# Staged loads, elementwise work moved from GpSimd and ScalarE to VectorE, and a new order of steps in an attention and channel-mix block

### Which function is being tuned?

```python
mod = (_silu(c) @ wmod).reshape(16, 6, 1, -1)
sa, ca, ga, sb, cb, gb = (mod[:, 0], mod[:, 1], mod[:, 2], mod[:, 3], mod[:, 4], mod[:, 5])
ga = (2 * (ga >= 0) - 1) * jnp.maximum(jnp.abs(ga), 0.25)        # gb likewise
h = _layernorm(x) * (1 + ca) + sa
x = x + ga * attention(h, in_proj_weight, out_proj_weight)       # causal, softmax over keys
h = _layernorm(x) * (1 + cb) + sb
h_prev = h shifted by one token, with a zero first
hr = mu_r * h + (1.0 - mu_r) * h_prev
hk = mu_k * h + (1.0 - mu_k) * h_prev
r = jax.nn.sigmoid(hr @ W_r.T)
x = x + gb * (r * (jnp.square(jax.nn.relu(hk @ W_k.T)) @ W_v.T))
```

### Which lines change?

SyncE waits, ahead of certain loads, until an earlier load has landed: the two weights of Q and K wait for the first x tile; x tile 1 and the weight of V wait for the first modulation weights; x tiles 2 and 3 wait for the weight of Q; the second modulation weights and the late weights wait for the weight of V. The first modulation weights (mod1_w) go from ScalarE's queue to SyncE's, the small tensor the other way, and the first x tile is issued ahead of both. VectorE takes the differences of chunks 0 and 1 and the final additions of chunks 0 to 2 from GpSimd, and the late norms (norm2) from ScalarE. There are 23 zero products in place of 14, and the order of the steps is new.

```diff
--- before.py
+++ after.py
@@ -22,9 +22,8 @@
 SCORE_STEPS = (3, 7)
 PT_PAIRS = 10
 BANKS = 8
-DVE_MIX = (2, 3, 4)
 NORMS = STAGES + len(CHUNKS)
-NORMS_ON_ACT = tuple(range(2, NORMS))
+NORMS_ON_ACT = (2, 3)
 QUARTER = P // 4
 HP = P // 2
 SCALE = 1.0 / D ** 0.5
@@ -56,26 +55,25 @@
 
 
 SCHEDULE = """
-load 4; load 8; load 0; silu; fill 1 0; mod 0; stats1 0 0; norm1 0 0; warm 0-1; mod_t 0; stats1 0 1; warm 2-6; load 7;
-norm1 0 1; warm 7; stats1 1 0; warm 8; xn_t 0 0; load 1; warm 9; load 2; warm 10; proj 0 1 0; xn_t 0 1; norm1 1 0;
-load 6; fill 0 0; proj 0 0 0; proj 0 1 1; xn_t 1 0; load 3; stack 0 1 0; stats1 1 1; fill 1 1; load 9; proj 0 0 1;
-proj 1 1 0; values 0 1; proj 1 0 0; max 0 0-1; stack 0 0 0; norm1 1 1; stack 0 1 1; max 0 2; stack 0 0 1; load 10;
-values 1 0; max 0 3-4; gate; max 0 5-6; xn_t 1 1; stack 1 1 1; fill 0 1; max 0 7; max 1 0-1; proj 1 1 1; max 1 2;
-mask 0 0; warm 11; max 1 3; stack 1 0 0; values 1 1; max 1 4; max_t 0; max 1 5-7; load 11; proj 1 0 1; mod 1; warm 12;
-max 1 8-10; values 0 0; stack 1 1 0; max 1 11; score 0 0 0; max 1 12-13; score 0 0 1; warm 13; mask 0 1; stack 1 0 1;
-max 1 14; load 12; score 0 0 2; mask 1 0; max 1 15; fold 0; mask 1 1; score 0 1 0; max 2 0; score 0 1 1; max 2 1;
-max_t 1; max 2 2-3; score 0 1 2; load 13; pv 0 0 0-1; max 2 4-5; score 1 0 0; max 2 6; pv 0 1 0; score 1 0 1-2;
-max 2 7; pv 0 1 1; max 3 0; score 1 0 3-4; max 3 1; score 1 0 5; head_t 0 0; score 1 0 6; max 3 2; gate_load;
-score 1 1 0; head_t 0 1; max 3 3-4; max_t 2; pv 1 0 0; max 3 5-7; pv 1 0 1; score 1 1 1; max 3 8; mask 2 0;
-score 1 1 2; mod_t 1; score 1 1 3; max 3 9; score 1 1 4; attn_t 0; max 3 10; score 1 1 5; max 3 11; out_proj 0;
-score 1 1 6; max 3 12; score 2 0 0; max 3 13-14; pv 1 1 0; score 2 0 1; max 3 15; stats2 0; score 2 0 2; pv 1 1 1;
-max_t 3; score 2 1 0-2; head_t 1 0; norm2 0; head_t 1 1; pv 2 0 0-1; attn_t 1; score 3 0 0-2; pv 2 1 0-1;
-score 3 0 3-4; mask 2 1; score 3 0 5; mask 3 0; xn2_t 0; head_t 2 0; out_proj 1; score 3 0 6; head_t 2 1;
-score 3 1 0-2; fold 1; stats2 1; pv 3 0 0-1; score 3 1 3-4; mix 0; score 3 1 5; attn_t 2; norm2 1; key 0; rec 0;
-mask 3 1; score 3 1 6; xn2_t 1; out_proj 2; pv 3 1 0; stats2 2; pv 3 1 1; mix 1; value 0; norm2 2; head_t 3 0-1;
-rec 1; attn_t 3; mix 2; xn2_t 2; finish 0; attn_t 4; key 1; out_proj 3-4; stats2 3-4; norm2 3; finish 1; value 1;
-norm2 4; mix 3-4; key 2; xn2_t 3; rec 2; xn2_t 4; value 2; finish 2; key 3; rec 3; key 4; value 3; finish 3; rec 4;
-value 4; finish 4
+stats1 0 0; silu; load 0; fill 1 0; load 5; norm1 0 0; warm 0-11; mod 0; load 8; load 7; load 1; warm 12-13; mod_t 0;
+warm 14-15; xn_t 0 0; stats1 0 1; stats1 1 0; warm 16-18; proj 0 1 0; norm1 0 1; values 0 0; norm1 1 0; xn_t 0 1;
+fill 0 0; load 9; warm 19; proj 0 0 0; xn_t 1 0; load 2; proj 0 0 1; load 3; proj 1 1 0; load 6; stats1 1 1;
+proj 0 1 1; values 0 1; norm1 1 1; warm 20; max 0 0-1; stack 0 1 0; stack 0 0 0; max 0 2; stack 0 0 1; stack 0 1 1;
+max 0 3-4; mod 1; fill 1 1; gate; max 0 5-7; xn_t 1 1; fill 0 1; proj 1 0 0; max 1 0; max_t 0; max 1 1; proj 1 1 1;
+max 1 2-3; values 1 1; max 1 4; score 0 0 0; stack 1 1 0; stack 1 0 0; max 1 5; score 0 0 1; max 1 6; score 0 0 2;
+max 1 7; score 0 1 0; max 1 8; mask 0 0; max 1 9-10; warm 21; max 1 11; warm 22; values 1 0; mask 0 1; max 1 12;
+mask 1 0; score 0 1 1; max 1 13; pv 0 0 0; stack 1 1 1; max 1 14-15; pv 0 0 1; max 2 0; score 0 1 2; max 2 1; max_t 1;
+max 2 2-4; proj 1 0 1; max 2 5; score 1 0 0-1; pv 0 1 0-1; score 1 0 2; max 2 6; score 1 0 3; head_t 0 0; score 1 0 4;
+max 2 7; load 10; score 1 0 5; head_t 0 1; score 1 0 6; stack 1 0 1; max 3 0; score 1 1 0; max 3 1; score 1 1 1;
+mod_t 1; max_t 2; score 1 1 2; max 3 2-3; pv 1 0 0; load 11; max 3 4-5; attn_t 0; load 12; max 3 6; mask 1 1; max 3 7;
+pv 1 0 1; score 1 1 3; max 3 8; score 1 1 4; max 3 9; gate_load; fold 0; score 1 1 5; max 3 10; score 1 1 6; max 3 11;
+score 2 0 0; max 3 12; score 2 0 1; max 3 13; mask 2 0; pv 1 1 0-1; max 3 14; score 2 0 2; max 3 15; head_t 1 0;
+out_proj 0; load 13; max_t 3; head_t 1 1; score 2 1 0-2; pv 2 0 0-1; attn_t 1; score 3 0 0-1; fold 1; score 3 0 2;
+mask 2 1; stats2 0; pv 2 1 0-1; score 3 0 3-5; head_t 2 0-1; mask 3 0; out_proj 1; norm2 0; attn_t 2; score 3 0 6;
+stats2 1; score 3 1 0-2; norm2 1; xn2_t 0; pv 3 0 0-1; score 3 1 3-6; mix 0; mask 3 1; xn2_t 1; out_proj 2; stats2 2;
+key 0; rec 0; pv 3 1 0-1; xn2_t 2; norm2 2; mix 1; value 0; head_t 3 0-1; finish 0; key 1; mix 2; attn_t 3; rec 1;
+out_proj 3; attn_t 4; stats2 3; value 1; norm2 3; out_proj 4; stats2 4; key 2; xn2_t 3; rec 2; finish 1; norm2 4;
+mix 3; xn2_t 4; mix 4; value 2; key 3; finish 2; rec 3; key 4; value 3; rec 4; finish 3; value 4; finish 4
 """
 
 
@@ -326,11 +324,20 @@
 
             def load(what):
 
+
+                if what in (7, 8):
+                    sp.wait_ge(x_loaded[0][0], 16)
+                elif what in (1, 9):
+                    sp.wait_ge(mod1_loaded, 16)
+                elif what in (2, 3):
+                    sp.wait_ge(qk_loaded[0], 16)
+                elif what == 6 or what >= 10:
+                    sp.wait_ge(v_loaded, 16)
                 if what < 4:
                     b, j = divmod(what, 2)
                     sp.dma_start(xin[:, b, 2 * j:2 * j + 2, :], x[b, :, 2 * j:2 * j + 2, :]).then_inc(x_loaded[b][j], 16)
-                elif what == 4:
-                    sp.dma_start(small_sb[:, :], small).then_inc(small_loaded, 16)
+                elif what == 5:
+                    sp.dma_start(mod1_sb[:, :, :], mod1_w).then_inc(mod1_loaded, 16)
                 elif what == 6:
                     sp.dma_start(mod2_sb, mod2_w).then_inc(mod2_loaded, 16)
                 elif what < 9:
@@ -620,7 +627,7 @@
             fn = nc.scalar.activation
 
 
-            act.dma_start(mod1_sb[:, :, :], mod1_w).then_inc(mod1_loaded, 16)
+            act.dma_start(small_sb[:, :], small).then_inc(small_loaded, 16)
 
             def full_bank(*step):
 
@@ -885,8 +892,7 @@
             def mix(c):
 
                 cols, at, n = chunk(c)[3:]
-                if c in DVE_MIX:
-                    difference(dve, v, c)
+                difference(dve, v, c)
                 if c == 0:
                     dve.wait_ge(small_loaded, 16)
                 else:
@@ -913,8 +919,6 @@
 
             def finish(c):
                 b, tiles, part = chunk(c)[:3]
-                if c < 3:
-                    return
                 slot = CHUNKS[c][0] % 2
                 dve.wait_ge(taken["dve"], PLAN[("value", c)][2][1])
                 v.tensor_tensor(y[slot][:, part, :], y[slot][:, part, :], xin[:, b, tiles, :], ALU.add).then_inc(out_added[c], 1)
@@ -1009,10 +1013,6 @@
                 nt = tiles_of(m)
                 g_.tensor_tensor(rs[:, m, 0:nt], nw[:, m, 0:nt], powers[:, 0:nt], ALU.pow).then_inc(rstd_ready[m], 1)
 
-            def mix(c):
-                if c not in DVE_MIX:
-                    difference(pool, g_, c)
-
             def fold(b):
 
                 pool.wait_ge(gate_loaded, 16 * B)
@@ -1022,16 +1022,8 @@
                     gates = gate_sb[:, b, k * E:(k + 1) * E].unsqueeze(1).to_broadcast([P, EC, E])
                     g_.tensor_tensor(dst[:, b, :, :], src, gates, ALU.mult).then_inc(gates_folded, 1)
 
-            def finish(c):
-                b, tiles, part = chunk(c)[:3]
-                if c >= 3:
-                    return
-                slot = CHUNKS[c][0] % 2
-                pool.wait_ge(taken["dve"], PLAN[("value", c)][2][1])
-                g_.tensor_tensor(y[slot][:, part, :], y[slot][:, part, :], xin[:, b, tiles, :], ALU.add).then_inc(out_added[c], 1)
-
             run({"stats1": lambda b, j: stats(2 * b + j), "stats2": lambda s: stats(STAGES + s), "mod": mod,
-                 "fill": fill, "gate": gate, "mask": mask, "mix": mix, "fold": fold, "finish": finish})
+                 "fill": fill, "gate": gate, "mask": mask, "fold": fold})
 
 
 def kernel(**inputs):
```

### What does the profiler show before the change?

The page is one execution under the profiler, slowest core; times in us unless marked ns, Lnnn a source line. Parts: engine busy times, 40 slices in busy tenths (PEclk is TensorE's granted clock), DMA queues, the critical chain, the costliest instruction groups (busy, mean ns, idle before and its releaser), DMA issues.

```text
span 140.6 us, 3243 instructions; the slowest of 8 cores (138.3 to 140.6 us)
## 1 busy us (share of the span) xinstructions
PE 126.9 (90%) x1280; PEld 93.0 (66%) x1280; DVE 91.7 (65%) x179; ACT 83.0 (59%) x121; POOL 48.8 (35%) x79
## 2 busy tenths in 40 slices
PE   0298999699999989998999999998999999999990
PEld 0135888476666757765656665767768768888880
DVE  0047785399999999878898797501645058393742
ACT  3462779425121177479709656999979912737650
POOL 5852101006920046249303023739193032115030
PEclk9999999999999999999999999999999999999999
DMA  2997177780077970260000000000000000200112
GB/s 84 258 338 219 50 249 247 247 249 10 6 256 239 326 236 1 63 175 2 5 9 0 5 0 0 14 0 5 0 0 0 5 0 0 79 0 2 75 51 101
DMA packets 9727, 12.67 MB, mean 90 GB/s; under 512 B 872, under 2 KB 7408, under 8 KB 9584
## 3 DMA queue, kind: packets, MB, share of 16 engines
q1 hardware_dynamic: 9568, 11.94, 26.2%
q10 hardware_dynamic: 144, 0.52, 1.5%
HBM read 4.98 MB, written 1.05 MB: 43 GB/s over the span
## 4 chain that ended last, share of the span: by engine, by line
PE 58%; DVE 18%; ACT 9%; DMA 7%; issue 5%; SPq 1%; ACTq 0%; DVEq 0%
PE ring L571 17%; PE ring L545 11%; DVE rmax L845 8%; PE ring L525 6%; ACT PT L673 6%; PE ring L488 5%; PE ring L598 5%; DVE rmax L837 4%; DMA Qs<-post_area 4%; DMA small_sb<-small 3%; PE ring L411 3%; PE ring L463 3%; DVE Qs L925 2%; PE ring L554 2%; DVE post_area L827 1%
## 5 line engine op out<-in xcount | busy, mean ns | idle before, releaser
L673 ACT ACTIVATE PT<-ring 128x1024 f32<-128x1024 f32 x40 | 38.9, 1039 | 7.5 <-PE ring L525 7.3
L845 DVE TENSOR_REDUCE rmax<-ring 128x2 f32<-128x768 f32 (+1 forms) x32 | 33.3, 1084 | 3.1 <-PE ring L500 2.9
L1003 POOL TENSOR_SCALAR_AFFINE_SELECT PT<-PT 128x512 f32<-128x512 f32 (+1 forms) x24 | 19.1, 806 | 37.3 <-ACT PT L673 37.0
L488 PE MATMUL ring<-Ks,Qs 64*128 64x256 f32 (+3 forms) x128 | 20.8, 378 | 2.1 <-DMA Qs<-post_area 1.2
L525 PE MATMUL ring<-Qs,Ks 64*128 64x256 f32 (+1 forms) x192 | 19.4, 307 | 1.6 <-ACT PT L673 1.2
L545 PE MATMUL ring<-PT,Va 128*32 128x256 f32 (+1 forms) x384 | 19.6, 346 | 0.0
L525 PEld LDWEIGHTS ring<-Qs,Ks 64*128 64x128 f32 x192 | 13.4, 186 | 6.2 <-ACT PT L673 2.6
L1010 POOL TENSOR_TENSOR rs<-nw,powers 128x2 f32<-128x2 f32 (+1 forms) x9 | 6.0, 669 | 30.3 <-DVE nw L774 30.2
L545 PEld LDWEIGHTS ring<-PT,Va 128*32 128x32 f32 x384 | 11.1, 109 | 7.0 <-issue 0.7
L463 PE MATMUL ring<-hT,qk_sb 128*128 128x256 f32 x64 | 15.1, 384 | 0.7 <-ACT hT L639 0.7
L488 PEld LDWEIGHTS ring<-Ks,Qs 64*128 64x128 f32 x128 | 10.9, 185 | 7.2 <-issue 2.5
(11 more groups left out here) (83 smaller groups left out, 179.6 us busy)
## 6 DMA issues: line engine op xcount, KB each, us to landing
Ks<-post_area SPq DMA_DIRECT2D x12, 256.0 KB, 3.2
Qs<-post_area SPq DMA_DIRECT2D x12, 256.0 KB, 3.3
xin<-x SPq DMA_DIRECT2D x4, 256.0 KB, 7.2
gated_w<-mod_w SPq DMA_DIRECT2D x1, 1024.0 KB, 9.8
late_sb<-late_w SPq DMA_DIRECT2D x4, 256.0 KB, 4.3
out<-post_area SPq DMA_DIRECT2D x3, 256.0 KB, 2.0
mod_sb<-mod_w ACTq DMA_DIRECT2D x1, 512.0 KB, 5.2
gate_sb<-gate_rows SPq DMA_DIRECT2D x2, 256.0 KB, 4.0
```

The lines of the kernel that those rows point to most:

```text
L488: mm(ring[:, banks[par], at:at + w], Qs[b][rows, n, q * P:(q + 1) * P], Ks[b][rows, n, 0:w], start=(at == 0), stop=False, skip_group_check ...
L673: fn(PT[:, k % PT_PAIRS, :, :], pair(("score", s, o, v)), ACT.Exp, scale=SCALE).then_inc(taken["act"], 1)
L845: v.tensor_reduce(out=rmax[:, s, qh, n:H:PAIRS], in_=banks[:, :, 0:(qh + 3) * P], axis=AX.X, op=ALU.max)\
L1003: g_.affine_select(out=part, in_=part, compare_op=ALU.is_ge, fill=0.0, base=0, pattern=[[0, 2], [0, heads], [1, P]], channel_multiplier=-1 ...
```

### How fast was the old version?

| | before |
|---|---|
| time, median of 3 | 143.22 us (142.19 to 143.74) |
| profiled execution: time / span of the slowest core | 142.39 us / 140.6 us |
| spans of the 8 cores | 138.3 to 140.6 us |
| granted TensorE clock, all cores | 0.996 to 1.000 of full speed |
| TensorE (PE) busy | 126.9 us (90%) |
| VectorE (DVE) busy | 91.7 us (65%) |
| ScalarE (ACT) busy | 83.0 us (59%) |
| GpSimd (POOL) busy | 48.8 us (35%) |
| chain that ended last | PE 58%, DVE 18%, ACT 9%, DMA 7%, issue 5% |

### What was predicted before the run?

TensorE was taken to bound the kernel from 28 to 120 us, with VectorE nearly as full until 60 us, so gains lay ahead of 28 us. Sum: 143.2 - 1.4 - 0.2 = 141.6 us, range 139.3 to 144.0 us.

### Faster or slower?

Faster: a run takes 1.1% less time than it did.

| | before | after |
|---|---|---|
| time, median of 13 each on one chip | 142.96 us (141.84 to 144.33) | 141.45 us (140.21 to 157.6) |
| profiled execution: time / span of the slowest core | 142.39 / 140.6 us | 142.12 / 140.2 us |
| mean span of the 8 cores | 139.4 us | 138.0 us |
| TensorE / VectorE busy | 126.9 / 91.7 us | 129.2 / 97.3 us |
| ScalarE / GpSimd busy | 83.0 / 48.8 us | 79.5 / 43.1 us |

The ratio of the times is 0.9886, with a 95% interval of 0.9847 to 0.9925: 1.1% faster. Any kernel here has now and then a slow run, in which the cores of one die show a lower clock (157.6 us is one); the ratios in this document are of fast runs alone.

The account below looks back on a forecast made before the run.

Parts of the forecast that it names:

- the head: All work ahead of the first row-maximum product; forecast to start that product 1.4 us earlier, the larger part of the gain.
- The first x tile's statistics start at 5.5 to 6 us, the first projection near 10.4: Start of kernel: first tile gets the DMA engines with the modulation weights; statistics before at 8.24 us, projection 2.5 us earlier.
- VectorE's statistics of tile 2 stand ahead of the norm of tile 1, tile 2 is held, so the second transposes come at about 15 us: Behind the first projection: part of its gain is given back, as tile 2 loads only after Q's weight, about 12 us.
- The first maximum product at 26 us, 1.4 us earlier: First row-maximum product, before at 27.42 us; the same seven projections and values products still lie ahead of it.
- Behind that TensorE's work is unchanged: From the first row maxima on: TensorE has the same work as before, so no gain is counted there.
- 0.2 us at the end, by fewer hops: Late part: VectorE, busy 6.6 of 14 us, takes differences, sums and norms; TensorE didn't wait for them, so only 0.2 us.
- The zero products cost nothing but three in the middle: TensorE's zero products: they fill idle time and cost nothing, except three in the middle, as before; no size given.
- The rival, 145 us: From 28 to 60 us VectorE is full; held loads and new order bring no gain; chance 0.18 of over 1% slower.

### Why was the prediction right or wrong?

The forecast was 141.6 us and faster by 1.1%; the change measured 141.45 us and faster by 1.1%, 95% interval 0.8 to 1.5%. The total came out for another reason than the one given: of the 1.6 us forecast, 1.4 lay in the head, which gave 0.3, and nothing in the work that gave 1.06. That these two errors cancel is luck.

**The main cause of the measured gain is the work behind the first row-maximum product: from there to the last value product each core takes 107.9 us instead of 109.0.** With the old loads and the old head, and only the new order, the moved work and the last two steps of the head exchanged, 107.9 to 108.0 us appeared on five of eight cores, and the kernel took 142.29 us against 142.76. It takes the new order and the moved work together, and for most of it also an early start of VectorE's first reduction (next paragraph). The moved work alone gave a ratio of 1.002 (0.998 to 1.006). The new order alone took 148.8 us against 143.9: TensorE waited 2.5 us for ScalarE's late norms and the part behind the last maximum product took 56.2 us instead of 51.4, and 57.3 us on four cores whose clock fell. With VectorE doing the late norms, differences and sums it takes 51.5 us, although VectorE is busy there for 32.5 us instead of 25.6. Which of the three moved pieces does it was not isolated; the wait points to the norms.

**Where the 1.06 us lie.** All of it is between the first and the last maximum product, 56.4 us instead of 57.5; behind that the kernel gives 0.1 us back. About 0.3 us is the order as such: with it, and VectorE's first reduction about as late as before, the stretch took 57.2 us. The other 0.8 us is VectorE's first reduction, which now starts 0.67 instead of about 1.4 us behind the first maximum product, since the last step ahead of it is a values product, which needs no subtraction from VectorE. In the new order this start is carried to the end: the cores of one run whose first reduction came 1.2 to 1.4 us behind took 56.9 to 57.1 us, those with 0.66 took 56.4, and from the first reduction to the last it was 56.4 to 56.6 us on all of them. In the old order the same 0.7 us was gained on four cores by exchanging two steps, and the stretch stayed 57.5 us, as the time between the reductions grew from 56.7 to 57.3 us. So in the old order TensorE's products set the pace there, and in the new one VectorE's reductions do. Which exchanges of steps within the stretch make that difference was not isolated.

**"The first x tile's statistics start at 5.5 to 6 us, the first projection near 10.4": the first size was off, the second right.** The statistics start at 3.7 us, the projection at 10.1 us in the mean of the cores, 2.4 us earlier than before. What made it is the tile's place as first in the queue, not the waits: without any wait of SyncE it started at 3.84 us in one run and 3.91 in another, and the first projection at 10.4 us in both.

**"VectorE's statistics of tile 2 stand ahead of the norm of tile 1, tile 2 is held, so the second transposes come at about 15 us": right,** 15.2 us in the mean, 0.8 us later than before. The weight of Q had landed well ahead of the estimate of 12 us, as tile 2 was issued behind it at 8.3 us; its statistics started at 13.0 us. Ahead of the second transposes TensorE did the first values product, 1.9 us that it had done in the middle before, and then waited 0.4 to 2.2 us.

**"The first maximum product at 26 us, 1.4 us earlier": the size was wrong.** It came at 25.76 us, but before it had been at 26.09 in the mean, and the 27.42 of the prediction was the latest of eight cores that ranged from 24.78. One core's start, with its wait of 1.24 us for a stacked Q, was taken for the kernel's. The term measured 0.3 us, or 0.6 without the one core whose clock fell. Of the 2.4 us gained at the first projection 2.1 were lost again: 1.3 us in the mean to the wait for the second norm, the rest behind it. Up to 1 us of the loss is the cost of SyncE's waits: without them the same kernel starts its maxima at 24.67 and 24.96 us in two runs, 1.2 to 1.9 us ahead of kernels with the old head on the same chips, where with them it is 0.6 to 0.8. Its spans on cores with an unfallen clock are 2.25 us under before's without the waits and 1.25 with them, on two chips. The waits put the third tile's statistics back by 1.5 us. Doing the norm of tile 1 ahead of the statistics of tile 2 brought the second transposes to 13.9 us and the maxima no earlier: VectorE then came to the statistics of tile 2 only at 14.0 us, and the next transposes waited for its norm.

**"Behind that TensorE's work is unchanged", so nothing was counted from there to the last steps: this is the step that failed.** The products are the same but for zero products and places; their pace is not. VectorE was busy 51.3 of 57.5 us between the first and last maximum product, and the order of the steps, and when VectorE starts, were worth 1.1 us there. The forecast took the stretch for full from VectorE's 30.8 of 32 us and TensorE's 89.6 of 92, and looked for gains only ahead of 28 us.

**"0.2 us at the end, by fewer hops": not seen.** The part behind the last maximum product is 0.1 us longer, and with the moved work alone it stayed at 51.4 us.

**"The zero products cost nothing but three in the middle": no cost was seen.** Nine more stand in the kernel, and two, not three, behind the first maximum product; the first projection was 2.4 us earlier in spite of them. No kernel was run without them.

**The rival, 145 us, with the maxima no earlier and TensorE short of banks, did not occur.** Its neighbour did: the new order can cost 4.9 us, by TensorE waiting for ScalarE's norms, when it comes without the moved work.

One cost stood in neither: behind a wait of 2.25 us on one core, and of 2.37 us on a core of a second run, TensorE's granted clock read 0.50 and 0.52 of full speed, its 1.2 GHz level, for about 3.4 us, and eight products took 3.5 and 3.6 us instead of 1.9. In a second comparison of the change 24 of 80 core executions had a lower mean clock, and spans 2.2 us longer; there the ratio was 0.997, not 0.989. The kernel before has such falls too, 21 of 152 on that chip, and with the wait for the second norm taken away by an exchange of two steps one core of eight still fell. On this the Trainium skill, page "TensorE: Matmul & The Clock Gate", section "HAM oscillation — how this bites in real kernels", says that a kernel whose TensorE waits for data at each tile has its clock throttled in the waits and starts the next products cold. The trace agrees in kind: both falls shown stand behind the longest wait, though the low clock began 0.8 to 1.0 us behind its end, and behind a wait of 2.08 us on another core of the first run there was none.

### What carries over to other kernels?

Judge an order of steps and a division of work among engines together: here the order alone cost 4.9 us, the moved work alone gave nothing, and both, with VectorE's first reduction early, gave 1.1 us. Put the load that is needed first ahead in the queue, and don't hold the others by semaphores unless a trace shows that they slow it; here the holding won 0.1 to 0.2 us on the first tile, cost 1.5 us on the third, and the kernel took 0.9815 and 0.9863 of before's time without it where it took 0.9886 and 0.9966 with it, each on another chip. Compare kernels core by core from a step that all share, since starts that differ by 2.6 us between cores hide a difference of 1 us that is nearly constant on each.

### What did the runs show of the hardware?

- From the first maximum product on, some 108 us of work on five engines repeat to 0.1 us over the cores of one execution and between executions (107.90 to 107.94 us in the change, 107.90 to 108.01 without its waits), while the start of that product differs by 2.6 us between the cores before the change, and by 1.4 us after it without the one core whose clock had fallen. In a second profile of the change two of five cores at full clock took 108.1 and 108.7 us instead.
- Over all profiles the clock fell to half for 3.4 us on 14 cores between 7 and 125 us. Each time TensorE had ended a wait of 1.0 to 2.4 us at most 2.1 us before. Waits of this length do not always bring it: four of eight cores fell behind the same waits of 0.9 and 1.0 us in the kernel with the new order alone, and one core had 2.08 us without a fall.
- On one chip, in three of the four kernels profiled there, the granted clock read 0.81 for some us with TensorE hardly idle, on all cores of one die for 15 us and of the other for 4 to 7 us, from 20 to 24 us on. Windows of the change without its waits, core 1:

```profile
24.00:28.00 4.00, 4.00 (x80) 3.30 (x78) 3.62 (x5) 4.00 (x5) 0.00 (x0) 0.81 0.75 254
28.00:38.00 10.00, 9.83 (x71) 7.01 (x67) 8.25 (x12) 3.40 (x7) 6.41 (x9) 0.81 0.07 22
38.00:60.00 22.00, 21.43 (x270) 15.04 (x268) 20.17 (x23) 11.48 (x15) 6.43 (x8) 1.00 0.40 138
```

  It made the stretch up to 1.4 us longer on those cores (57.83 us against 56.38 at full clock, both without the waits); no run here shows what sets it off.
- A tile of 256 KB issued at 0.81 us had its first use at 3.7 us when one 512 KB load stood behind it, and at 3.8 to 3.9 us in the mean with the other loads issued behind it without a wait.
